# Two-bank score tiles, one exponential for two heads, and a denominator column in V, in a two-attention block

## The edit

- The scores of one step go to one of two pairs of banks (P0 and P1, or P2 and P3), by turns, and one exponential reads both banks of a pair, 1024 elements per partition (512 in b). Both heads share one bias. The mask is one instruction for both heads.
- V holds 65 columns per head, the last one all ones, so that the PV matmul of the first head also gives its denominator, in row 64 of P4. In attention a the denominator needs all key tiles and the unmasked exponentials: on a masked tile a second matmul, with a weight tile `zv` of 64 columns of zeros and one of ones, adds it, and on a tile beyond the causal range `zv` alone. The second head keeps a D matmul (P6, without a `tile_position`) and its PV (P5).
- All units of the next chunk's projections use bank P7 alone. In attention a the two projections that the rotary embedding needs now follow each other in that bank, so the second waits until the square and the first rotary product of the first have been read out; the norms of Q and K follow each other there too.
- `dinv` is no longer double-buffered, the output projection's weight slots lie in the same place as `dinv`, and the output projection uses P6 and P7.

```diff
+    def prd2(self, eng, banks, fn, waits=(), inc=None):
+        inc = inc or {"v": "vec", "s": "act"}[eng]
+        tok = self.op(eng, fn, list(waits) + [self.pw[b] for b in banks], inc=inc)
+        for b in banks:
+            self.pr[b].append(tok)
         return tok
...
-    P = [nc.alloc_psum_tensor(f"P{i}", [128, 512], F32) for i in range(8)]
+    PPf = [nc.alloc_psum_tensor("PPa", [128, 1024], F32),
+           nc.alloc_psum_tensor("PPb", [128, 1024], F32)]
+    P = [PPf[0][:, 0:512], PPf[0][:, 512:1024],
+         PPf[1][:, 0:512], PPf[1][:, 512:1024]]
+    P += [nc.alloc_psum_tensor(f"P{i}", [128, 512], F32)[:] for i in range(4, 8)]
...
+        vz3 = k.op("v", lambda e: e.memset(zv[:, 0:64], 0.0), inc="vec")
+        vz4 = k.op("v", lambda e: e.memset(zv[:, 64:65], 1.0), inc="vec")
+        zv_tok = vz4
...
-                    toks = []
-                    w = k.takepr(2) + k.takepr(3)
                     wt0, sl0 = wtok[(mi0, c)]
-                    w.append(wt0)
+                    k.twait(k.takepr(7) + [wt0, last_xn, last_ln_act, old_tok])
+                    wb0 = wsl[sl0]
+                    for ccx in range(CC):
+                        tk = k.mmw(7, lambda e, ccx=ccx, q0=q0, wb0=wb0:
+                                   e.matmul(P[7][:], wb0[:, ccx * 128:ccx * 128 + 128],
+                                            sb["xn"][:, ccx * S + q0:ccx * S + q0 + QCA],
+                                            start=(ccx == 0), stop=(ccx == CC - 1)),
+                                   start=(ccx == 0), stop=(ccx == CC - 1), nowait=True)
...
+                    tsq = k.prd("s", 7, lambda e, dst=dst: e.square(dst, P[7][:]),
+                                waits=[prev_norm.get((pair, qc % 2))])
+                    prev_sq[(pair, qc % 2, c)] = tsq
                     if a:
+                        t1 = k.prd("v", 7, lambda e, q0=q0: e.tensor_mul(
+                            rp1[:], P[7][:], csA[:, q0:q0 + QCA]),
+                            waits=[cst_tok, rope_prev[0], tsq])
                         wt1, sl1 = wtok[(mi0 + 1, c)]
-                        w.append(wt1)
+                        k.twait(k.takepr(7) + [wt1])
+                        wb1 = wsl[sl1]
                         for ccx in range(CC):
...
+                        wfree[sl1] = tk
+                        t2 = k.prd("v", 7, lambda e, q0=q0: e.tensor_mul(
+                            rp2[:], P[7][:], csB[:, q0:q0 + QCA]))
                         tq = k.op("v", lambda e, q0=q0, dstQ=dstQ: e.tensor_add(
                             dstQ[:, q0:q0 + QCA], rp1[:], rp2[:]), waits=[t1, t2], inc="vec")
                         rope_prev[0] = tq
...
                     for pair in range(2):
                         src_a = (qsq_a if pair == 0 else ksq_a)[:, (qc % 2) * QCA:(qc % 2 + 1) * QCA]
+                        k.twait(k.takepr(7) + [prev_sq[(pair, qc % 2, c)]])
+                        tn = None
...
+                            tn = k.mmw(7, lambda e, src_a=src_a, hh=hh:
...
+                                       nowait=True, noinc=(hh == 0))
+                        k.pw[7] = tn
...
-                    bnk = 2 + tt % 2
+                    bnk = 7
                     k.twait(k.takepr(bnk) + [wt_v, old_tok])
...
-                    ev = k.prd("v", bnk, lambda e, tt=tt, bnk=bnk: e.tensor_copy(
-                        VT[:, tt * 128:tt * 128 + 128], P[bnk][:, 0:128]))
+                    dst = VT[:, tt * 130:tt * 130 + 130].rearrange(
+                        "p (b c) -> p b c", c=65)[:, :, 0:64]
+                    src = P[bnk][:, 0:128].rearrange("p (b c) -> p b c", c=64)
+                    ev = k.prd("v", bnk, lambda e, dst=dst, src=src: e.tensor_copy(dst, src),
+                               waits=[vz1 if tt == 0 else None, vz2 if tt == 0 else None])
...
-                    w = k.takepr(0) + k.takepr(1)
+                    pb = j % 2
+                    w = k.takepr(2 * pb) + k.takepr(2 * pb + 1)
                     if j == 0:
                         w += [qk_done, tbias]
                     k.twait(w)
...
-                        sl4 = (hh * 2 + j % 2) * QC
-                        texp = k.prd("s", bnk, lambda e, bnk=bnk, eb=eb, hh=hh, bias_ap=bias_ap:
-                                     e.activation(eb, P[bnk][:, 0:QC], AF.Exp,
-                                                  bias=bias_ap[:, hh:hh + 1], scale=0.125),
-                                     waits=[tbias, econs.get((hh, j % 2))])
...
+                        k.mmw(2 * pb + hh, lambda e, hh=hh, kt=kt, q0=q0, pb=pb, Qh=Qh, Kh=Kh:
+                              e.matmul(P[2 * pb + hh][:, 0:QC],
+                                       Kh[64 * hh:64 * hh + 64, kt * 128:kt * 128 + 128],
+                                       Qh[64 * hh:64 * hh + 64, q0:q0 + QC],
+                                       start=True, stop=True),
+                              nowait=True, noinc=(hh == 0))
+                    sl4 = (j % 2) * 2 * QC
+                    eb2 = ebuf[:, sl4:sl4 + 2 * QC]
+                    if QC == QCA:
+                        src = PPf[pb][:, 0:1024]
+                        dst = eb2
+                    else:
+                        src = PPf[pb][:].rearrange("p (b c) -> p b c", c=512)[:, :, 0:QC]
+                        dst = eb2.rearrange("p (b c) -> p b c", c=QC)
+                    texp = k.prd2("s", (2 * pb, 2 * pb + 1),
+                                  lambda e, src=src, dst=dst, bias_ap=bias_ap:
+                                  e.activation(dst, src, AF.Exp,
+                                               bias=bias_ap[:, 0:1], scale=0.125),
+                                  waits=[tbias, econs.get(j % 2)])
...
+                        mb2 = embuf[:, sl4:sl4 + 2 * QC]
+                        r = (kt - 4 * qc) if a else (kt - 2 * qc + 2)
+                        msl = mask[:, r * QC:r * QC + QC]
+                        tmask = k.op("v", lambda e, mb2=mb2, eb2=eb2, msl=msl:
+                                     e.tensor_tensor(
+                                         mb2.rearrange("p (b c) -> p b c", c=QC),
+                                         eb2.rearrange("p (b c) -> p b c", c=QC),
+                                         msl.rearrange("p (b c) -> p b c", b=1).broadcast_to(
+                                             (128, 2, QC)),
+                                         ALU.mult),
+                                     waits=[texp, cst_tok, emcons.get(j % 2)],
+                                     inc="vec")
+                        pv_use = mb2
...
                     if first_d:
-                        w += k.takepr(6) + k.takepr(7)
+                        w += k.takepr(4) + k.takepr(6) + [vt_done, zv_tok]
                     if first_pv:
-                        w += k.takepr(4) + k.takepr(5) + [vt_done]
...
-                        dmm = k.mmw(6 + hh, lambda e, hh=hh, d_src=d_src,
-                                    st=first_d, sp=last_d:
-                                    e.matmul(P[6 + hh][32 * hh:32 * hh + 1, 0:QC],
-                                             sb["ones_bf"][:, 0:1], d_src,
-                                             start=st, stop=sp,
-                                             tile_position=(0, 32 * hh)),
...
+                    if (not a) or (pv_lo <= kt < pv_hi and pv_use is eb2):
+                        fa = k.mmw(4, lambda e, kt=kt, src=(pvA if not a else ebA),
+                                   st=first_d, sp=last_d:
+                                   e.matmul(P[4][0:65, 0:QC],
+                                            VT[:, kt * 130:kt * 130 + 65],
+                                            src, start=st, stop=sp),
+                                   start=first_d, stop=last_d, nowait=True)
+                    elif in_pv:
+                        if last_d:
+                            k.mmw(4, lambda e, kt=kt, pvA=pvA:
+                                  e.matmul(P[4][0:64, 0:QC],
+                                           VT[:, kt * 130:kt * 130 + 64],
+                                           pvA, start=False, stop=False),
+                                  start=False, stop=False, nowait=True, noinc=True)
+                            fa = k.mmw(4, lambda e, dsrcA=dsrcA:
+                                       e.matmul(P[4][0:65, 0:QC], zv[:, 0:65], dsrcA,
+                                                start=False, stop=True),
+                                       start=False, stop=True, nowait=True)
+                        else:
+                            k.mmw(4, lambda e, dsrcA=dsrcA, st=first_d:
+                                  e.matmul(P[4][0:65, 0:QC], zv[:, 0:65], dsrcA,
+                                           start=st, stop=False),
+                                  start=first_d, stop=False, nowait=True, noinc=True)
+                            fa = k.mmw(4, lambda e, kt=kt, pvA=pvA:
```

(126 more changed lines are left out.)

110 lines of the change are left out of this document (35 added, 75 removed).

## The computation

```python
def _L0_attn_a_ref(x, w_q, w_k, w_v, w_o):          # 16 heads of 64, rotary, S = 2048
    ...
    scores = jnp.einsum('bqhd,bkhd->bhqk', q, k) / math.sqrt(d)
    coefs = jax.nn.softmax(scores, axis=-1)             # over all keys
    coefs = jnp.where(causal[None, None], coefs, 0.0)   # the mask comes after it
    out = jnp.einsum('bhqk,bkhd->bqhd', coefs, v).reshape(B, S, H)
    return out @ w_o.T

def _L0_attn_b_ref(x, Wq, Wk, Wv, Wo):               # 16 heads of 64, window of 256 keys
    ...
    scores = jnp.einsum('bhqd,bhkd->bhqk', Q, K) * scale + mask
    weights = jax.nn.softmax(scores, axis=-1)
    out = jnp.einsum('bhqk,bhkd->bhqd', weights, V)
    ...

x = x + _L0_attn_a_ref(_layernorm(x), ...)
x = x + _L0_ffn_ref(_layernorm(x), ...)
x = x + _L0_attn_b_ref(_layernorm(x), ...)
x = x + _L0_ffn_ref(_layernorm(x), ...)
```

## Where the time went without the edit

| quantity | value |
|---|---|
| time, median of 2 runs | 6403.01 us (6398.05 to 6407.97) |
| the profiled execution's own time | 6408.08 us |
| its span, slowest core (all cores) | 6406.5 us (6366.5 to 6406.5) |
| busy: PE, PEld, DVE, ACT | 4137.6 (65%), 1603.4 (25%), 2094.7 (33%), 1322.6 (21%) us |
| chain that ended last, by engine | PE 54%, DVE 18%, ACT 10%, another core or an unknown queue 9%, issue 7% |
| from 1000 to 1500 us (attention a): PE, DVE, ACT busy, granted clock | 330.49, 201.14, 206.38 us, 0.67 |
| from 4000 to 4500 us (attention b): the same | 277.11, 289.39, 133.92 us, 0.67 |
| from 3000 to 3500 us (feed-forward): the same | 451.59, 98.28, 42.39 us, 0.94 |

### Its profile

The page is one execution under the profiler, slowest core; times in us unless marked ns, Lnnn a source line. Parts: engine busy times, 40 slices in busy tenths (PEclk is TensorE's granted clock), DMA queues, the critical chain, the costliest instruction groups (busy, mean ns, idle before and its releaser), DMA issues.

```text
span 6406.5 us, 54760 instructions; the slowest of 8 cores (6366.5 to 6406.5 us)
## 1 busy us (share of the span) xinstructions
PE 4137.6 (65%) x18464; PEld 1603.4 (25%) x18464; DVE 2094.7 (33%) x3539; ACT 1322.6 (21%) x2310; POOL 10.0 (0%) x23
## 2 busy tenths in 40 slices
PE   0001666776666564798989884555554568998988
PEld 0000212221222111333334331222221123333433
DVE  0003434433344335212121224565556532212121
ACT  0001144434433432101010112222222210101010
POOL 0000000000000000000000000000000000000000
PEclk9998756766676556899999986666665789999998
DMA  9995000000000000233333320000000023333334
GB/s 133 123 111 78 9 9 9 9 1 9 9 2 1 1 9 13 101 136 112 125 125 128 116 108 5 6 8 8 6 2 6 17 92 128 122 132 112 128 122 158
DMA packets 72809, 404.35 MB, mean 63 GB/s; under 512 B 8384, under 2 KB 8768, under 8 KB 44128
## 3 DMA queue, kind: packets, MB, share of 16 engines
q1 hardware_dynamic: 70192, 342.06, 14.8%
q0 software_dynamic: 2352, 58.79, 8.2%
HBM read 451.22 MB, written 67.11 MB: 81 GB/s over the span
## 4 chain that ended last, share of the span: by engine, by line
PE 54%; DVE 18%; ACT 10%; another core or an unknown queue 9%; issue 7%; DMA 2%; DVEq 0%; ACTq 0%; POOL 0%; SPq 0%; POOLq 0%
PE P L1041 9%; PE P L495 8%; ACT ebuf L692 8%; PE P L1048 8%; PE P L1089 7%; PE P L681 4%; PE P L1078 3%; PE P L1005 3%; PE P L1012 3%; DVE nacc L545 2%; PE P L596 2%; PE P L834 2%; DMA sgsu<-sgsu_bf 2%; PE P L735 2%
## 5 line engine op out<-in xcount | busy, mean ns | idle before, releaser
L692 ACT ACTIVATE ebuf<-P,bias_sb 128x512 bf16<-128x512 f32 (+1 forms) x1504 | 848.7, 616 | 1094.5 <-PE P L681 1008.1
L495 PE MATMUL P<-xn,w 128*128 128x512 bf16 x1536 | 507.4, 499 | 199.4 <-DVE nacc L545 92.4
L1041 PE MATMUL P<-xn,eg 128*128 128x512 bf16 x2048 | 576.8, 433 | 0.0
L681 PE MATMUL P<-Qh,Kh 64*128 64x512 bf16 (+1 forms) x1504 | 360.5, 468 | 264.2 <-ACT ebuf L692 259.0
L1048 PE MATMUL P<-xn,eg 128*128 128x512 bf16 x2048 | 524.8, 402 | 0.0
L1055 DVE TENSOR_TENSOR t2b<-silu_t,P 128x512 bf16<-128x512 bf16 x256 | 175.9, 687 | 911.1 <-PE P L1048 911.1
L348 PE MATMUL P<-lnbf,ones_bf 128*128 128x512 bf16 x128 | 65.6, 512 | 625.2 <-ACT lnbf L338 623.2
L1089 PE MATMUL P<-hh,dw 128*128 128x512 bf16 x2048 | 452.5, 379 | 0.0
L1053 ACT ACTIVATE silu_t<-P 128x512 bf16<-128x512 f32 x256 | 152.8, 597 | 1131.3 <-PE P L1041 1131.3
L735 PE MATMUL P<-ebuf,ones_bf 128*1 128x512 bf16 x1024 | 270.2, 525 | 93.7 <-DVE aout L797 60.5
L495 PEld LDWEIGHTS P<-xn,w 128*128 128x128 bf16 x1536 | 175.0, 120 | 505.1 <-issue 447.4
(11 more groups left out here) (127 smaller groups left out, 3556.0 us busy)
## 6 DMA issues: line engine op xcount, KB each, us to landing
eg<-expgu_bf SPq DMA_DIRECT2D x128, 1024.0 KB, 4.8
sgsu<-sgsu_bf SPq DMA_DIRECT2D x128, 512.0 KB, 3.3
dw<-dwcc_bf SPq DMA_DIRECT2D x64, 1024.0 KB, 6.1
sd<-sd_bf SPq DMA_DIRECT2D x64, 512.0 KB, 3.3
expgu_bf<-expgu POOLq DMA_DIRECT2D x4, 4096.0 KB, 421.5
x<-xin SPq DMA_DIRECT2D x8, 1024.0 KB, 130.0
sgsu_bf<-sgsu POOLq DMA_DIRECT2D x1, 8192.0 KB, 289.3
dwcc_bf<-dwcc POOLq DMA_DIRECT2D x1, 8192.0 KB, 552.6
```

The lines of the kernel that those rows point to most:

```text
L495: e.matmul(P[2 + bi][:], wb[:, ccx * 128:ccx * 128 + 128], sb["xn"][:, ccx * S + q0:ccx * S + q0 + QCA], start=(ccx == 0), stop=(ccx == CC ...
L681: e.matmul(P[bnk][:, 0:QC], Kh[64 * hh:64 * hh + 64, kt * 128:kt * 128 + 128], Qh[64 * hh:64 * hh + 64, q0:q0 + QC], start=True, stop=True),
L692: e.activation(eb, P[bnk][:, 0:QC], AF.Exp, bias=bias_ap[:, hh:hh + 1], scale=0.125),
L1041: e.matmul(P[pp][:], eg_sl[sl][:, (h2 * 8 + ccx) * 128:(h2 * 8 + ccx) * 128 + 128], sb["xn"][:, ccx * S + q0:ccx * S + q0 + QCA], start=(c ...
```

## Expected

TensorE's order was taken to bound attention a's steps. Shorter steps (-225 us), lost overlap and `zv` matmuls (+60), rotary stops (+110), norms and V tiles (+35) summed to -20 us: 6380 us, between 6180 and 6570.

## Measured

Slower: a run takes 2.0% more time than it did.

The changed kernel is slower: the ratio to the kernel before is 1.0202, with a 95% interval of 1.0183 to 1.0221. In some executions of either kernel the cores of one die ran at a lower clock than the others, and these are left out of every time, ratio and comparison here, though not of the medians (6648.39 us of 11 after, 6453.79 us of 10 before). The kernel before took 6396 to 6408 us and the changed one 6521 to 6540 us.

The account below looks back on a forecast made before the run.

Parts of the forecast that it names:

- The gain: In 323 attention a steps without a projection, a second score-bank pair removes the wait: 0.7 us each, about 225 us less.
- The step of 1.4 us: Attention a, step without a projection: taken as 1.4 us after the change, against 2.11 us before.
- the 1.5 us that the forecast had there: Attention a, causal tile at the profiled clock: TensorE sets the pace with about 1.5 us of matmuls per step.
- The stops in the middle of the rotary projections: With P7 alone, each of 64 rotary projections stops 1.5 us with handovers, longer at a group's start: 110 us more.
- The step that failed: Norms and V tiles in both attentions, with P7 alone: 35 us more.
- The matmuls that no longer overlap and the extra zero-weight matmuls: Some 20 projection steps in each of seven chunks: first head's lost overlap and `zv` matmuls, about 0.43 us each, 60 us.
- The strongest counter-case: Clock stays low, second head's D and PV don't overlap: steps win 100 us, stops cost 250; 6613 us; slower: 0.23.

## Review

### Why the prediction was wrong

The forecast was a slight gain, 6380 us; the kernel became 2.0% slower. The main cause is that all projection units of the next chunk share one PSUM bank, P7. With two banks for them again, in the order of before, and everything else of the change kept, the two attentions took 274.2 us less (1527.2 and 1061.6 us in place of 1713.8 and 1149.2), and the kernel 6266 us, in one execution, in place of 6521 to 6540. The second cause is matmuls that stopped overlapping: 140.2 us, given back when denominators and V products ran in pairs as before. Against these stand 266.5 us of gain, which is what the rest of the change brought when both costs were taken away (the costs together: 382.0 us). 382.0 less 266.5 is the 115.5 us by which the two attentions grew. These figures compare single cores; by the medians of the cores the gain is 250 us and the costs 379.

- **The gain, forecast as 225 us from steps that no longer wait for the exponential: right, in part by luck.** In the kernel without the two costs, going back to one pair of score banks made attention a 202.5 us longer (1442.4 to 1644.9 us), and b only 0.2, though 50.8 of the 259.0 us of waits for the exponential lay there. That includes what the clock gave there, 0.81 of full speed with two pairs and 0.66 with one. The step of 1.4 us agrees with the 1.35 us measured in the changed kernel where the clock is high, but for another reason: four groups of matmuls at the high clock, not three at the low one or the exponential, which takes 1.11 us. At the low clock a step took 2.17 us, not the 1.5 us that the forecast had there, because the second head's denominator did not overlap with its V product. Some 46 us more (62 against the slowest core before) came from what else the change does in a, the single exponential and mask among it; the forecast had no term for them.
- **The stops in the middle of the rotary projections, forecast as 110 us more than before: right, by the waits.** TensorE waited 138.5 us there, 64 times, mostly 1.7 us (1.5 forecast) and 6.4 us at the start of six query groups, where VectorE is busy with two reciprocals of 3.35 us. With its other waits for rotary products that makes 150.4 us, against 35.0 before the change. The matmuls behind the 6.4 us ran at half the clock.
- **The step that failed: 35 us for norms and V tiles in both attentions.** TensorE's waits for these rose by 183 us: for V tiles from 1.4 to 132.1 us, for norms from 92.4 to 144.8. A V tile matmul is short, so its stop looked cheap; but it stands before the next scores and the broadcast in TensorE's program order, and its read-out stands behind the reciprocals on VectorE. In attention b a query group with V tiles took 17.3 us in place of 13.6 (14.6 with two banks), while a group without projection units took 10.9 us in both kernels. Single bank and stops, forecast as 145 us, cost 274.2.
- **Ahead of the first step.** The first chunk's projections have no steps between them to fill a stop. The first scores started 118.2 us into attention a and 87.2 into b, against 83.6 and 71.8 before the change and 76.0 and 69.0 with two banks: 50 us of the loss lie there. The forecast priced these units like the others.
- **The matmuls that no longer overlap and the extra zero-weight matmuls, forecast as 60 us in some steps of attention a: 140.2 us, 78.6 in a and 61.6 in b.** This term failed too. The forecast counted the extra matmuls and took the second head's pair for overlapping. It did not overlap: a denominator with one column and the V product with 64 columns ran one after the other, wherever a step of either attention has both. Padding the denominator's weights to 64 columns let them start 0.01 us apart and took 128 us off the kernel; giving the one-column matmul an explicit position changed nothing (6536 to 6539 us). The extra zero-weight matmuls were still in the padded kernel, so they can account for little. The Trainium skill's page "TensorEngine Tiling (Array Packing)", section "Tiling Modes", says that "Changing tiling mode (not just tile) drains the TensorE"; the trace agrees in that the 1- and 64-column pair started 0.52 us apart and two of 64 columns 0.01 us. That one column counts as another mode than 64 is read from this; no row of the trace names the mode.
- **The strongest counter-case**, 6613 us, named the right two costs (stops and missing overlap). It had the gain too low (100 us), from a clock that stays low, while the clock of a rose from 0.64 to 0.84. It also had nothing on where the loss falls: mostly in b, where the second pair of banks gains nothing and both costs are paid.

That a unit with one bank has to stop at all follows from its order: fill, read out, fill again. The Trainium skill's page "PSUM — Partial Sum Buffer", section "PSUM bank collisions raise a hardware error", adds that two engines may not use one bank in the same 32 partitions at once, even at different columns; no run here shows that. Whether P7 split into column halves would do for V tiles was not run. Which share of the 274.2 us belongs to V tiles, norms and rotary pairs is read from waits only, and the three largest of these waits add up to 387.6 us, since norms and rotary products were waited for before as well and part of a removed wait comes back in the stop at the end of a group, where TensorE waits for the reciprocals and read-outs that the broadcast needs (237.5 us with one bank, 340.8 with two).

### What to carry to other kernels

Before banks are moved from background work to the main loop, list for each background unit who reads its bank, what stands before that reader on its engine, and what stands behind the unit on TensorE: a single bank can turn each read-out into a stop of the whole in-order queue (here at all 64 rotary projections and 79 of the 256 V tiles). Here one row of another bank held the denominator, and that freed a second bank for them. Look in the timeline whether small matmuls that should share the array do overlap: here one of 1 column and one of 64 did not, and padding the first to 64 columns took 128 us off the kernel.

### What was unexpected of the hardware

- Two matmuls at disjoint columns of the array (one of 1 column at 0, one of 64 at 64) ran one after the other, 0.52 us from start to start, while two of 64 columns started 0.01 us apart and two of 1 column (at 0 and 32) overlapped too, both done in 0.59 us.
- One exponential over two banks takes 1.11 us for 1024 elements, against 1.26 us for two of 512; over two half-used banks 0.69 us against 0.84 us for two of 256.
- The granted clock went up to 0.84 in attention a though TensorE was busy for 1144.7 of 1713.8 us there and for 1124.2 of 1707.0 us, at 0.64, before. After a stop of 7.4 us and one of 1.8 us the first steps ran at a granted clock of 0.50, the low one of the two levels, 1.2 GHz (0.58 us for a matmul that streams 512 columns), and later ones at 1.00, 2.4 GHz (0.38 us).
